# Gated feed-forward with 4-bit rounding: the rounding offset by a maximum inside VectorE's sums, and its removal moved between engines

### What is the reference?

```python
def fp4_quant_dequant(x):          # blocks of 16 along the last dimension
    scale = jnp.maximum(jnp.max(jnp.abs(xb), axis=-1, keepdims=True) / 6.0, 1e-12)
    xn = xb / scale
    idx = jnp.searchsorted(_MID, jnp.abs(xn))      # _GRID = 0 .5 1 1.5 2 3 4 6
    return _GRID[idx] * jnp.sign(xn) * scale       # nearest grid value

def fp4_linear(x, w):
    return jnp.einsum('bsk,nk->bsn', fp4_quant_dequant(x), fp4_quant_dequant(w))

gate = fp4_linear(x, w_gate)       # 256 -> 704
y = fp4_linear(x, w_up)            # 256 -> 704
h = jax.nn.silu(gate) * y
return fp4_linear(h, w_down)       # 704 -> 256
# used as: x = x + 0.5 * ffn(layernorm(x)), twice
```

### Which lines change?

The number that VectorE adds is now made within the sum: ScalarE scales the absolute value by STEP in the same activation, and VectorE's one instruction takes the maximum with LEAST and adds y. For x, VectorE subtracts the same number again with a second such instruction, and GpSimd only multiplies by the scale. For h, ScalarE makes the number again in two activations (Relu with bias -LEAST, Identity with bias LEAST), one iteration after VectorE's sum, and GpSimd subtracts and multiplies as before, but for tile t - 2 where it was tile t - 1.

```diff
+LEAST = 1.5 * STEP
...
+        least = sb("least", [P, 2])
...
+        class QuantiseMax(Quantise):
...
+                if step == 3:
+                    e.wait_ge(*self.at)
+                    e.scalar_tensor_tensor(out=blocks(self.y), in0=blocks(self.src), scalar=-BELOW,
+                                           in1=self.spread(self.rs), op0=ALU.mult, op1=ALU.mult).then_inc(*self.scaled.up)
+                if step == 4:
+                    e.wait_ge(*self.magnitude(self.number + 1))
+                    e.scalar_tensor_tensor(out=self.r, in0=self.c, scalar=LEAST, in1=self.y, op0=ALU.max,
+                                           op1=ALU.add).then_inc(*dv.up())
+                    self.at = dv.now()
+                if step == 5:
+                    e.wait_ge(*self.at)
+                    e.scalar_tensor_tensor(out=self.r, in0=self.c, scalar=LEAST, in1=self.r, op0=ALU.max,
+                                           op1=ALU.subtract).then_inc(*self.summed.up)
+
+            def scalar(self, e):
+                e.wait_ge(*self.scaled(self.number + 1))
+                e.activation(self.c, self.y, ACT.Abs, scale=STEP).then_inc(*self.magnitude.up)
+
+            def gpsimd(self, e):
+                e.tensor_tensor(blocks(self.out), blocks(self.r), self.spread(self.s),
+                                ALU.mult).then_inc(*self.done.up)
+
+        class QuantiseLeast(QuantiseMax):
...
+                if step == 4:
+                    e.wait_ge(*self.magnitude(self.number + 1))
+                    e.scalar_tensor_tensor(out=self.r, in0=self.c, scalar=LEAST, in1=self.y, op0=ALU.max,
+                                           op1=ALU.add).then_inc(*self.summed.up)
+
+            def scalar_least(self, e):
+                e.wait_ge(*self.summed(self.number + 1))
+                e.activation(self.c, self.c, ACT.Relu, bias=least[:, 0:1]).then_inc(*sc.up())
+                e.wait_ge(*sc.now())
+                e.activation(self.c, self.c, ACT.Identity, bias=least[:, 1:2]).then_inc(*self.whole.up)
+
+            def gpsimd(self, e):
+                e.wait_ge(*self.whole(self.number + 1))
+                e.tensor_tensor(self.r, self.c, self.r, ALU.subtract).then_inc(*pl.up())
+                e.wait_ge(*pl.now())
+                super().gpsimd(e)
...
                 def quantise_x(t):
-                    return QuantiseFour(XN[t % 2][:], D, P, TMX[t % 2], XQ[t % 4][:], xsum, xq_ok).events(t, xy, xabs)
+                    return QuantiseMax(XN[t % 2][:], D, P, TMX[t % 2], XQ[t % 4][:], xsum, xq_ok).events(t, xy, xabs)
 
                 def quantise_h(t):
-                    return QuantiseFour(HB[t % 2][:], H1, P, TMH[t % 2], HQ[t % 3][:, 0:H1], hsum, hq_ok).events(t, hy, habs)
+                    return QuantiseLeast(HB[t % 2][:], H1, P, TMH[t % 2], HQ[t % 3][:, 0:H1], hsum, hq_ok).events(
+                        t, hy, habs).after(hwhole)
 
                 def order(t):
 
                     xs = [("x", i) for i in range(6)] if t + AHEAD < T else []
-                    hs = [("h", i) for i in range(6)] if 1 <= t <= T else []
+                    hs = [("h", i) for i in range(5)] if 1 <= t <= T else []
...
                                 e.activation(HT[m % 2][0][:], phf[:, 0:W1], ACT.Copy).then_inc(*hhi.up)
+                            if 2 <= t <= T + 1:
+                                quantise_h(t - 2).scalar_least(e)
                             if t + AHEAD < T:
                                 quantise_x(t + AHEAD).scalar(e)
...
-                            if 1 <= t <= T:
-                                m = t - 1
-                                e.wait_ge(*hsum(m + 1))
+                            if 2 <= t <= T + 1:
+                                m = t - 2
                                 if m >= 3:
                                     e.wait_ge(*hturn(m - 2))
                                 quantise_h(m).gpsimd(e)
```

More of the change, by code:

```diff
@@ L205, in scalar, with events, vector @@
                 e.activation(self.c, self.y, ACT.Abs).then_inc(*self.magnitude.up)
+        class QuantiseMax(Quantise):
+            def events(self, n, scaled, magnitude):
+                self.number, self.scaled, self.magnitude = n, scaled, magnitude
+                return self
+            def vector(self, e, step):
+                if step < 3:
+                    super().vector(e, step)
+                if step == 3:
[17 more added lines that the diff above has]
+                                ALU.mult).then_inc(*self.done.up)
@@ new lines, in build_program, with after, vector @@
+        class QuantiseLeast(QuantiseMax):
+            def after(self, whole):
+                self.whole = whole
+                return self
+            def vector(self, e, step):
+                if step < 4:
+                    super().vector(e, step)
+                if step == 4:
[12 more added lines that the diff above has]
+                super().gpsimd(e)
@@ L211, in _ @@
                 def _(e):
+                    e.memset(least[:, 0:1], -LEAST)
+                    e.memset(least[:, 1:2], LEAST)
                     e.memset(eps[:], LN_EPS).then_inc(*eps_ok.up)
@@ L1562, in ffn1 @@
                 hsum, hq_ok, hturn, hhi = (event(f"f1_{n}") for n in ("hsum", "hq", "hturn", "hhi"))
-                hleft, hlo = event("f1_hleft"), event("f1_hlo")
+                hleft, hlo, hwhole = event("f1_hleft"), event("f1_hlo"), event("f1_hwhole")
                 xy, xabs, hy, habs = (event(f"f1_{n}") for n in ("xy", "xabs", "hy", "habs"))
@@ L1828, in ffn1 @@
                 for ev in (xn_ok, xsum, xq_ok, xturn, xhi, xleft, xlo, gate_ok, sg_ok, up_ok, h_ok, hsum, hq_ok, hturn,
-                           hhi, hleft, hlo, xy, xabs, hy, habs, down_ok, u_ok):
+                           hhi, hleft, hlo, xy, xabs, hy, habs, hwhole, down_ok, u_ok):
                     ev.close(T)
```

### What did one profiled run look like?

One profiled execution on the slowest core, in us unless ns is written; L12 is line 12 of the kernel. 1 busy time (PEld: TensorE's weight loads), 2 busy tenths in 40 slices (PEclk: granted clock), 3 DMA queues, 4 the chain that ended last, 5 costly groups with the idle time before them and its releaser, 6 DMA issues. The chain is left out here.

```text
span 3420.3 us, 54248 instructions
## 1 busy us (share of the span) xinstructions
PE 3212.1 (94%) x20420; PEld 2117.2 (62%) x20420; DVE 2529.7 (74%) x4826; ACT 2023.8 (59%) x3764; POOL 736.3 (22%) x740
## 2 busy tenths in 40 slices
PE   7999979997999979988999999999999999997999
PEld 6899967776899969963444333344333333332998
DVE  7433658766433689948888888998888999972997
ACT  5544534335544545542777777777677777765554
POOL 3322334443322355520000000000000000001665
PEclk9999989999999989996999989999989999987999
DMA  3210210002211200023003030302003030000000
GB/s 127 79 44 32 62 45 1 1 2 78 73 44 38 62 1 1 1 76 49 14 26 50 2 39 2 39 1 31 9 2 38 2 39 2 2 2 0 13 14 25
DMA packets 60930, 99.91 MB, mean 29 GB/s; under 512 B 7632, under 2 KB 44160, under 8 KB 57984
## 3 DMA queue, kind: packets, MB, share of 16 engines
q1 hardware_dynamic: 54144, 78.62, 10.5%
q0 software_dynamic: 6528, 17.83, 1.6%
HBM read 65.36 MB, written 30.93 MB: 28 GB/s over the span
## 5 line engine op out<-in xcount | busy, mean ns | idle before, releaser
L2186 DVE TENSOR_REDUCE smxp<-psum 128x1 f32<-128x512 f32 x2048 | 1277.3, 683 | 159.0 <-PE psum L2051 144.9
L2146 ACT ACTIVATE spr<-psum 128x512 f32<-128x512 f32 x2048 | 1082.5, 599 | 453.6 <-PE psum L2070 445.5
L2070 PE MATMUL psum<-sqs,sks 50*128 50x512 f32 x2048 | 754.7, 470 | 5.4 <-ACT spr L2146 2.8
L2051 PE MATMUL psum<-sks,sqs 48*128 48x512 f32 x2048 | 678.4, 458 | 13.2 <-DMA sqs<-q_parts 12.8
L2051 PEld LDWEIGHTS psum<-sks,sqs 48*128 48x128 f32 x2048 | 292.7, 199 | 523.3 <-issue 462.0
L2084 PE MATMUL psum<-spr,sv 128*32 128x512 f32 x4096 | 576.9, 636 | 1.8 <-ACT spr L2146 0.7
L2070 PEld LDWEIGHTS psum<-sqs,sks 50*128 50x128 f32 x2048 | 323.3, 194 | 199.0 <-ACT spr L2146 167.9
L1801 POOL MEMSET fhqb<- 128x64 f32 x3 | 0.3, 152 | 1651.5 <-POOLq L1964 1651.5
L490 PE MATMUL psum<-w_a,hsa_hi 128*128 128x256 f32 (+1 forms) x1088 | 198.4, 281 | 0.1
L490 PE MATMUL psum<-w_b,hsb_hi 128*128 128x256 f32 (+1 forms) x1088 | 197.2, 280 | 0.4 <-DVE hsb_lo L740 0.4
L490 PEld LDWEIGHTS psum<-w_a,hsa_hi 128*128 128x128 f32 x1088 | 176.2, 189 | 12.6 <-DVE hsa_lo L740 1.2
(11 more groups left out here) (417 smaller groups left out, 6149.8 us busy)
## 6 DMA issues: line engine op xcount, KB each, us to landing
sks<-q_parts SPq DMA_DIRECT2D x42, 256.0 KB, 9.4
sqs<-q_parts SPq DMA_DIRECT2D x42, 256.0 KB, 19.8
q_parts<-spart SPq DMA_DIRECT2D x16, 512.0 KB, 3.0
f_routed_a<-yoa SPq DMA_DIRECT2D x9, 512.0 KB, 2.9
f_routed_b<-yob SPq DMA_DIRECT2D x9, 512.0 KB, 2.9
x<-in_L_attn_x_dram SPq DMA_DIRECT2D x8, 512.0 KB, 7.3
yoa<-in_L_ffn_w_dram SPq DMA_DIRECT2D x16, 256.0 KB, 2.6
xga<-f_sorted_a SPq DMA_DIRECT2D x8, 512.0 KB, 3.8
```

The source lines that it names most:

```text
L2051: e.matmul(bank(what), QS[n % 2][rows, pr, q0:q0 + P], KS[n % 2][rows, pr, jc * GW:(jc + 1) * GW], start=True, stop=True, tile_position=(H ...
L2070: e.matmul(st[s % 3], KS[n % 2][rows, pr, jt * P:(jt + 1) * P], QS[n % 2][rows, pr, ic * GW:(ic + 1) * GW], start=True, stop=True, tile_po ...
L2146: e.activation(PR[j % 2][:, hq, :], st[s % 3], ACT.Exp, scale=float(DH) ** -0.5).then_inc(*exp_ok.up)
L2186: e.tensor_reduce(out[:, r // (2 * GT * IC), r // (2 * IC) % GT, r // 2 % IC, r % 2:r % 2 + 1], bank(what), AX.X, ALU.max).then_inc(*pm_fr ...
```

### How long did it take before?

| | |
|---|---|
| median of 3 runs | 3412.04 us |
| the profiled execution | 3422.33 us, span 3420.3 us |
| mean granted TensorE clock | 0.950 |
| TensorE busy | 3212.1 us, 94% |
| VectorE busy | 2529.7 us, 74% |
| ScalarE busy | 2023.8 us, 59% |
| GpSimd busy | 736.3 us, 22% |

### What was predicted before the run?

ScalarE's loop was to bound both passes at 8.36 us a tile. Over 29 tiles of each, 25 + 9 = 34 us, plus 5 us for the drains, gave 3451 us, 1.1% slower; range 3428 to 3472 us.

### What happened to the run time?

The edit cost 0.76% of the run time.

The changed kernel took 3454.83 us (median of 22 runs) against 3428.58 us of the kernel before (22 runs): ratio of times 1.0076, with a 95% interval of 1.0054 to 1.0097. That is 26 us slower, between 19 and 33 us. The profiled execution of after took 3426.54 us, the lowest of its 22 times, with a mean granted clock of 0.968 against 0.950 in the one of before. The two whole spans, 3420.3 and 3424.8 us, therefore say little, and the comparison is made within the two passes of the gated feed-forward.

The account below looks back on a forecast made before the run.

Parts of the forecast that it names:

- the chain from gate product to gate product: ScalarE's loop in both gated feed-forward passes: 3.53 + pair 1.8 + x's absolute value 0.42 + 2.61, sum 8.36 us.
- The tile was summed to 8.36 us: Both passes: ScalarE's new loop takes 8.36 us a tile, against 7.49 us before in the second and 8.06 in the first.
- The pair was estimated at 1.8 us: ScalarE, two dependent 704-wide activations between the copy of the turned gated rows and x's absolute value: 0.9 us each.
- The stretch from gate product to pair: ScalarE's loop, before the pair: 3.53 us, taken from gate product to x's absolute value in the profile before.
- 34 us: Both passes, 29 tiles each with all stages in flight: 25 us added in the second plus 9 in the first.
- 0.87 and 0.30: Time added per tile by ScalarE's loop: 0.87 us in the second pass, 0.30 us in the first.
- A step beside the sum: First pass: its 8.06 us a tile was put down to VectorE also making the tile statistics.
- The same reading of the second pass: Second pass: relief of VectorE and GpSimd shortens nothing, as TensorE, nearly gapless, sets the pace at 7.49 us.
- The drains were entered at 5 us together: End of each pass: each drain adds the pair about once, 5 us for the two together.
- The strongest way to the other side: ScalarE's waits swallow the pair; first pass falls to TensorE's 7.49 us: 3395 us. Faster by over 1%: chance 0.03.

### Why was the prediction right, and where its terms were off?

The prediction said 3451 us, 39 us slower, for ScalarE's pair in the chain from gate product to gate product. Measured were 26 us (19 to 33), ratio 1.0076. That 3454.83 us lies so near 3451 us is luck in part: the forecast was added to 3412.04 us, the median of three runs, and over 22 runs the kernel before took 3428.58 us. A loss of under 1%, which is what came, had the smaller chance, 0.40 against 0.57 for a larger one.

**The main cause was named rightly and is shown.** The gated rows' offset, made again by two dependent activations of ScalarE, stands between the high copy of the turned rows and the absolute values, so the low copy of h, the low half of the down product and the next gate product come later by the pair. The tile (the interval from one SiLU to the next, in full flow) went from 7.50 to 8.10 us in the second pass. That is less than the pair's 1.70 us, since ScalarE's wait for VectorE behind it is gone: the gated rows' absolute value now starts 0.30 us after x's, where it had started 1.35 us after it. With GpSimd's two operations on the gated rows cut to 64 of 704 columns it stayed at 8.10 us; with the pair moved as well to the end of ScalarE's iteration it was 7.30 us, and with the pair cut to 16 columns and GpSimd's work whole it was 7.40 us. In the first pass the two limits lie close together: there the pair cut to 16 columns gave uneven tiles, 8.57 us in the mean, as GpSimd then held VectorE's scaling of the gated rows for up to 2.42 us, and with both cut it was 7.30 us.

**The tile was summed to 8.36 us and measured 8.11 us.** The pair was estimated at 1.8 us and took 1.70. Slightly more, 0.12 us, was missed on x's absolute value: its duration, 0.42 us, was entered, but the next activation, which does not depend on it, starts 0.30 us after it. The stretch from gate product to pair, 3.53 us in the sum, was 3.50. The Trainium skill, "ScalarE: Activation LUTs", section "What ACT_TABLE_LOAD costs", says that back-to-back activations overlap by about 93 ns and that an activation with a bias pointer takes about 280 ns plus 0.833 ns per column, by which, as an estimate, one of 704 columns would take 0.87 us. The trace agrees on both: x's absolute value is 0.40 us long with the next activation 0.30 us after its start, and the biased one takes 0.88 us. The second activation of the pair depends on the first, and there the interval, 0.90 us, is no shorter than the duration.

**Over the tiles it was 10.9 us and not 34 us.** Two things made this difference. The excess per tile was 0.60 and 0.08 us, not 0.87 and 0.30. Over some 27 intervals of each pass this is 18 us. And the early tiles gained: the third interval between SiLUs fell from 9.8 to 6.1 us in each pass.

**A step beside the sum failed as well:** the first pass's 8.06 us a tile were put down to VectorE's own work, the tile statistics among it, and no relief was counted there. With x's part alone (VectorE subtracts x's offset, the gated rows are rounded as before) the first pass fell from 8.06 to 7.65 us a tile and the whole kernel to a ratio of 0.9966 (0.9935 to 0.9997): 0.43 us of the tile had been VectorE waiting for GpSimd's multiplication of x. This changed nothing in the sum, as ScalarE's loop with the pair, 8.1 us, is longer than either. It changes what the gated rows' part costs: 0.49 us a tile in the first pass, of which 0.08 is left to see. The same reading of the second pass, that nothing gained shortens it, held (7.50 to 7.47 us with x's part alone), though the 7.30 us with both the pair and GpSimd's work cut show that 0.2 us of its tile was not TensorE's own.

**The drains were entered at 5 us together and measured 15.4 us.** The pair was counted once in each (at 1.8 us that is 3.6 us and not 5, and nothing else in the prediction makes up the rest). But the pair and GpSimd now come one iteration later, so a tile in the drain goes around a ring of turn, high copy, pair, subtraction, multiplication, next turn: the last turns of the second pass came 7.28 and 6.76 us apart, against 6.11 and 4.30 us before. With GpSimd's two operations on the gated rows cut to 64 columns the drain was back to 21 us from 28.

**The opening was not in the sum and took 4.5 us, both passes together.** It comes with x's part: with that part alone the openings were 20.1 and 19.9 us too, against 17.8. Without x's subtraction GpSimd starts the low weights of the second pass 10.3 us after the first weight copy where it was 11.2, now ahead of VectorE's scaling of x; that scaling took 3.14 us where it had taken 0.63, and ScalarE waited 3.38 us for it with the first gate product behind.

The total came near because the too large tile term and the missing drain and opening partly cancelled; the three sizes separately were 34, 5 and 0 us in the prediction and 10.9, 15.4 and 4.5 us in the traces.

**The strongest way to the other side** said that ScalarE's waits would swallow the pair and that VectorE and GpSimd would stop blocking each other in the first pass. The second half was real: with x's part alone the first pass took 7.65 us a tile, though not the 7.49 us that this way had given it. The first did not happen, since the pair stood behind SiLU in an in-order queue, as the prediction held. Moving it ahead of SiLU with all work in place did not help either: 3506.1 us against 3427.02 us, ratio 1.0216 (1.0178 to 1.0253), because GpSimd then ran on top of VectorE's scalings and the tile rose to 9.07 us.

What stays open: the gated rows' part alone was not run; the 39.0 us that it costs is the difference of the two passes between the changed kernel (582.1 us) and x's part alone (543.1 us). Why the early interval fell from 9.8 to 6.1 us was not taken apart. It comes with the gated rows' part, as with x's part alone the interval was still 9.85 and 8.92 us; in before TensorE had stood idle 3.57 us there and its granted clock then was 0.50 (the level of 1.2 GHz) from 3182 to 3188 us, while after shows 1.00 from 3155 to 3173 us.

### What carries over to other kernels?

Before moving work to an engine with idle time, find out at which point of its queue the idle time lies, and whether the work stands ahead of something that a slower loop waits for: here 1.7 us in its given place cost 0.8 us a tile over the floor of 7.30, and at the end of the queue nothing, once GpSimd's operations on the gated rows were short. Then ask what the work releases: the same move started GpSimd's operations on top of VectorE's, and without shortening those it was worse than the place it left. Use start-to-start intervals for a chain of activations rather than durations, and walk through the drain and the opening by themselves, where a lag of one more iteration shows in full.

### What did the runs show of the hardware?

A VectorE pass with both inputs in SBUF, the engines' working memory, does not slow down in proportion beside GpSimd, it ends after it: passes of 0.36 to 0.88 us when free took up to 3.4 us, and those of 256 columns ended some 0.3 us, those of 704 columns some 0.74 us behind the end of a GpSimd operation that had started first. The product of the gated rows, which has one input in the matmul results' memory, kept its 0.88 us beside GpSimd's operations on the gated rows, and so did the reduction over 704 columns, with one input (0.88 us). The busy columns count the blocked time as work: VectorE showed 40.00 of 40.00 us in after and 28.74 with GpSimd's operations short, at the same tile. The Trainium skill, "SBUF — State Buffer", section "SBUF: two separate sides", describes this as an exclusive lock on a port pair which a VectorE instruction with two such inputs, or in a 2-port mode, and a GpSimd operation that reads SBUF take for the whole instruction. The trace agrees for two inputs, by the lengths above. It also has a pass with one input that was held up: with the pair at the end, a VectorE pass over 44 columns with a single input and no second tensor took 1.69 us beside a GpSimd subtraction of 1.70 us, and 0.19 us without; no run here shows in which mode it ran.

GpSimd loses in the same way: its multiplication of x by the scales took 1.15 us in the second pass of before, where it met VectorE's scaling of the gated rows, and 0.62 us after, where it met no pass with two inputs in SBUF.
